# Score products in two half arrays, the last probabilities added by an accumulating DMA, and expert 0 begun block by block

### Which function is being tuned?

```python
# x: [2048, 128]; every stage gets a layer norm of x and is added to x
# layer 0: gated linear memory (not touched), then 8 experts, best 2 of each token
scores = softmax(x @ gate_w.T); top_scores, sel = top_k(scores, 2)
y = (silu(x_sorted @ w1[e]) * (x_sorted @ w3[e])) @ w2[e]      # width 256
out = zeros.at[tok_sorted].add(y * scores_sorted[:, None])
# layer 1: 16 query heads of 64, one shared key and value head of 64
q = (x @ Wq + bq).reshape(B, S, 16, 64); k = x @ Wk + bk; v = x @ Wv + bv
w = softmax(einsum("bshd,btd->bhst", q, k) / 8)
out = einsum("bhst,btd->bshd", w, v).reshape(B, S, 1024) @ Wo + bo
# then a feed-forward of width 512 with relu
```

### Which lines change?

Three parts.

1. Scores. The low query part (`qlow`) now lies in both partition halves, and a second key array `klh` holds the parts of `khl` with the halves exchanged (eight DMAs of 64 partitions, once). Each product has 64 rows; the two key tiles of a step use the two halves of the array and two banks. The maximum is added in even steps by a product of a constant (`ones16`) with `minus_max`, and in odd steps, as before, placed by ScalarE. The row of the maximum in `qlm` and its DMA, and GpSimd's copies of the keys into `kh1`, are gone.
2. Denominator. GpSimd adds 6 of the 7 further steps; step 8 is added to `acc` by a DMA that accumulates, issued by GpSimd. The fold is gone, and TensorE sums both halves of `acc`.
3. Experts. Expert 0 starts on block 0 while blocks 1 to 3 are being normalised, the gate products follow its sixth piece, the two best gates are found by two rounds of maximum and first place instead of by comparing all pairs, and the outputs of expert 0 go to four banks.

```diff
+        klh = sb("klh", [P, T], F16)
-        ADDS = STEPS - 1
+        ADDS = STEPS - 2
...
+            def swap_keys(b, half):
+                cols = slice(BT * b, BT * (b + 1))
+                sp.wait_ge((kh_ready, kl_ready)[half], b + 1)
+                sp.dma_start(klh[DK * (1 - half):DK * (2 - half), cols],
+                             khl[DK * half:DK * (half + 1), cols]).then_inc(keys_swapped, 16)
...
-            def fold(turn, c):
-                pool.wait_ge(pool_acc, turn * (HEADS * ADDS) + (c + 1) * ADDS)
-                nc.gpsimd.tensor_tensor(acc[:, c % 2, 0, :], acc[:, c % 2, 0, :], acc[:, c % 2, 1, :],
-                                        ALU.add).then_inc(folded, 1)
+            def add_last(turn, c):
+                pool.wait_ge(p_ready, turn * (HEADS * STEPS) + (c + 1) * STEPS)
+                pool.wait_ge(pool_acc, turn * (HEADS * ADDS) + (c + 1) * ADDS)
+                nc.gpsimd.tensor_tensor(turned[:, :], zero[:, :], zero[:, :], ALU.add)
+                pool.dma_start(acc[:, c % 2, :, :], pr[:, STEPS - 1, :, :], accum_op=ALU.add).then_inc(last_added, 16)
...
+                    if j == STEPS - 1:
+                        act.wait_ge(last_added, turn * (16 * HEADS) + 16 * c)
...
+            def first_expert():
+                transpose_xn(2, 0, 4)
+                transpose_xn(2, 1, 5)
+                pe.wait_ge(ew_in[0], 48)
+                pe.wait_ge(ew_split, 1)
+                for n in range(UP):
+                    if n % 2 == 0:
+                        pe.wait_ge(xlow_ready, n // 2 + 1)
+                    expert_up(0, n, 0)
+                    if n == 1:
+                        transpose_xn(2, 2, 6)
+                    if n == 3:
+                        transpose_xn(2, 3, 7)
+                    if n == 5:
+                        gates()
+                    if n % 2 == 0 and n > 0:
+                        expert_down(0, n // 2 - 1, 0, True)
...
+            def half_products(at, c, j, keys, queries, first=False, last=False, placed=False):
+                for a, cols in enumerate(key_tiles(j)):
+                    half = slice(DK * a, DK * (a + 1))
+                    done = mm(bank(at + a), keys[a][half, cols], queries[half, c % RING, :], start=first, stop=last,
+                              skip_group_check=placed)
+                return done
+
+            k_high, k_low = (khl, klh), (klh, khl)
...
-                for a, keys in enumerate(key_tiles(j)):
-                    mm(bank(a), khl[:, keys], qhh[:, slot, :], start=True, stop=False)
-                    if j == 0 and a == 0:
-                        pe.wait_ge(ql_ready, turn * HEADS + c + 1)
-                        pe.wait_ge(max_in[c % 2], turn * (8 * HEADS) + 16 * (c // 2 + 1))
-                    last = mm(bank(a), kh1[:, keys], qlm[:, slot, :], start=False, stop=True)
+                half_products(0, c, j, k_high, qhh, first=True)
+                half_products(0, c, j, k_low, qhh)
+                if j == 0:
+                    pe.wait_ge(low_doubled[c % 2], turn * (8 * HEADS) + 16 * (c // 2 + 1))
+                half_products(0, c, j, k_high, qlow)
+                if j == 0:
+                    pe.wait_ge(minus_in[c % 2], turn * (8 * HEADS) + 16 * (c // 2 + 1))
+                for a in range(2):
+                    half = slice(DK * a, DK * (a + 1))
+                    last = mm(bank(a), ones16[half, :], minus_max[half, c % 2, :], start=False, stop=True)
                 last.then_inc(st_ready, 1)
...
-                for a, keys in enumerate(key_tiles(j)):
-                    mm(bank(2 + a), khl[:, keys], qhh[:, c % RING, :], start=False, stop=False, skip_group_check=True)
+                half_products(2, c, j, k_high, qhh, placed=True)
+                half_products(2, c, j, k_low, qhh, placed=True)
...
-                mm(bank(2), kh1[0:DK, keys[0]], qlm[0:DK, slot, :], start=False, stop=True, skip_group_check=True)
-                mm(bank(3), khigh[DK:2 * DK, keys[1]], qlow[DK:2 * DK, slot, :], start=False, stop=True,
-                   skip_group_check=True).then_inc(st_ready, 1)
+                half_products(2, c, j, k_high, qlow, last=True, placed=True).then_inc(st_ready, 1)
...
-                pe.wait_ge(folded, turn * HEADS + c + 1)
-                sum_columns(c, [acc[:, c % 2, 0, :]])
+                pe.wait_ge(last_added, turn * (16 * HEADS) + 16 * (c + 1))
+                sum_columns(c, [acc[:, c % 2, a, :] for a in range(2)])
```

More of the change, by code:

```diff
@@ L84, in build @@
         ident16 = sb("ident16", [P, P], F16)
+        ones16 = sb("ones16", [P, P], F16)
         mask = sb("mask", [P, P])
@@ L90, in build @@
         minus_half = sb("minus_half", [P, NT])
-        earlier = sb("earlier", [P, EXPERTS, EXPERTS])
+        desc = sb("desc", [P, EXPERTS])
         wqkv = sb("wqkv", [P, 3 * P])
@@ L148, in build @@
         probs = sb("probs", [P, NT, EXPERTS])
-        cmp_gt = sb("cmp_gt", [P, NT, EXPERTS, EXPERTS])
-        cmp_eq = sb("cmp_eq", [P, NT, EXPERTS, EXPERTS])
-        rank = sb("rank", [P, NT, EXPERTS])
+        pick = sb("pick", [P, NT, EXPERTS])
+        first = sb("first", [P, NT, EXPERTS])
+        rest = sb("rest", [P, NT, EXPERTS])
         gatew = sb("gatew", [P, NT, EXPERTS])
         khl = sb("khl", [P, T], F16)
-        kh1 = sb("kh1", [DK + 1, T], F16)
         khh = sb("khh", [P, T], F16)
@@ L170, in build @@
         warm = sb("warm", [P, 1])
+        turned = sb("turned", [P, 1])
         cmax = sb("cmax", [P, 2, TPB, 2])
@@ L193, in build @@
          gt_psum, act1_ready, hid_ready, down_psum, down_added, kp_psum, khh_ready, kh_ready, kl_ready, vp_psum, v_copied, v_ready,
-         bo_added, q_psum, qh_ready, ql_ready, st_ready, p_ready, pv_done, pool_acc, folded, mx_ready, mx_free,
+         bo_added, q_psum, qh_ready, ql_ready, st_ready, p_ready, pv_done, pool_acc, mx_ready, mx_free,
          rowmax_ready, max_out, o_copied, o_added, den_psum, den_added, rden_ready, rden_out,
          share_in, spread, shifted, normed, pj_psum, ot_ready, tp_psum, wo_added, b2_added, ff_psum, ff_ready,
-         fo_psum, fo_added, y_out, klm_ones, wq_scaled, placed, khigh_in) = (sem(n) for n in """
+         fo_psum, fo_added, y_out, wq_scaled, placed, keys_swapped, last_added) = (sem(n) for n in """
             w_first w_in consts pool_step dve_step xn_ready xnT_psum xnT_ready var_ready rstd_ready ab_exp
@@ L210, in build @@
         q_doubled = [sem(f"q_doubled{b}") for b in range(2)]
-        max_in = [sem(f"max_in{b}") for b in range(2)]
         minus_in = [sem(f"minus_in{b}") for b in range(2)]
@@ L231, in build @@
         UP = 2 * NB
+        LOGITS = 6
+        DOWN0 = (4, 5, 7, LOGITS)
         NF = FF // P
-        ADDS = STEPS - 1
+        ADDS = STEPS - 2
         def attention(engine, head):
@@ L294, in _ @@
                                      ).then_inc(sub_in[b], 16)
-            sp.wait_ge(x_added, NB)
+            sp.wait_ge(qo_sbuf, SUB)
             def load_expert(e, s):
@@ L337, in double_low @@
                 sp.wait_ge(ql_ready, turn * HEADS + c + 1)
-                sp.dma_start(qlow[DK:2 * DK, c % RING, :], qlm[0:DK, c % RING, :]).then_inc(low_doubled[c % 2], 16)
+                sp.dma_start(qlow[DK:2 * DK, c % RING, :], qlow[0:DK, c % RING, :]).then_inc(low_doubled[c % 2], 16)
             def head(turn, c):
@@ L357, in place_max @@
                 sp.dma_start(minus_max[:, c % 2, :], maxima[0, :].partition_broadcast(P)).then_inc(minus_in[c % 2], 16)
-                sp.dma_start(qlm[DK:DK + 1, c % RING, :], maxima).then_inc(max_in[c % 2], 16)
             double_query(0, 0)
@@ L363, in _ @@
             double_low(0, 1)
-            for b in range(NB):
+            def swap_keys(b, half):
                 cols = slice(BT * b, BT * (b + 1))
-                sp.wait_ge(kh_ready, b + 1)
-                sp.dma_start(khigh[DK:2 * DK, cols], khl[0:DK, cols]).then_inc(khigh_in, 16)
+                sp.wait_ge((kh_ready, kl_ready)[half], b + 1)
+                sp.dma_start(klh[DK * (1 - half):DK * (2 - half), cols],
+                             khl[DK * half:DK * (half + 1), cols]).then_inc(keys_swapped, 16)
+            for b in range(2):
+                swap_keys(b, 0)
+                swap_keys(b, 1)
+            for b in range(2, NB):
+                swap_keys(b, 0)
             place_max(0, 0)
+            for b in range(2, NB):
+                swap_keys(b, 1)
             attention(sp, head)
@@ L402, in _ @@
             nc.gpsimd.memset(minus_half[:, :], -0.5)
[L404 to L407, removed]
+            nc.gpsimd.memset(ones16[:, :], MSPLIT / DK)
+            for e in range(EXPERTS):
+                last = nc.gpsimd.memset(desc[:, e:e + 1], float(EXPERTS - e))
+            last.then_inc(consts, 1)
             def rsqrt_rows(k, b):
@@ L464, in _ @@
                                             ALU.add).then_inc(a_ready, 1)
-            for b in range(NB):
-                rsqrt_rows(2, b)
```

(162 more changed lines are left out.)

18 lines of the change are left out of this document (4 added, 14 removed).

### Where does the old version spend its time?

The page is one execution under the profiler, slowest core; times in us unless marked ns, Lnnn a source line. Parts: engine busy times, 40 slices in busy tenths (PEclk is TensorE's granted clock), DMA queues, the critical chain, the costliest instruction groups (busy, mean ns, idle before and its releaser), DMA issues.

```text
span 1722.7 us, 28927 instructions
## 1 busy us (share of the span) xinstructions
PE 1602.0 (93%) x9896; PEld 690.3 (40%) x9896; DVE 1127.7 (65%) x1604; ACT 959.1 (56%) x1155; POOL 1337.7 (78%) x701
## 2 busy tenths in 40 slices
PE   3899988999799999999999999999999999999988
PEld 2798875666322222332232223223222322323336
DVE  6996565557666667666755776676677577677612
ACT  4000103333477776676666766676666676678752
POOL 5895223211499999999988998998899899899990
PEclk8999997999799999999999999999999999999999
DMA  2111101000100121112112111210210121111100
GB/s 79 37 24 29 40 21 28 20 18 11 24 13 13 16 41 16 17 14 38 14 16 39 16 16 13 41 13 13 40 16 13 15 42 17 13 24 27 16 4 25
DMA packets 60896, 40.16 MB, mean 23 GB/s; under 512 B 28720, under 2 KB 55888, under 8 KB 60752
## 3 DMA queue, kind: packets, MB, share of 16 engines
q1 hardware_dynamic: 60320, 38.10, 12.3%
q10 hardware_dynamic: 432, 0.21, 0.1%
HBM read 25.26 MB, written 4.37 MB: 17 GB/s over the span
## 4 chain that ended last, share of the span: by engine, by line
PE 64%; DVE 16%; issue 8%; DMA 6%; POOL 3%; ACT 3%; DVEq 0%; SPq 0%; POOLq 0%; ACTq 0%
PE ps L1377 20%; PE ps L1364 6%; DVE cmax L985 5%; PE ps L1325 4%; PE ps L1339 4%; PE ps L1263 3%; PE ps L1329 3%; DMA minus_max<-maxima 3%; DMA maxima<-m 3%; PE ps L1350 2%; POOL acc L524 2%; PE ps L1214 2%; PE ps L1156 2%; DVE osum L1006 2%; PE ps L1411 2%
## 5 line engine op out<-in xcount | busy, mean ns | idle before, releaser
L524 POOL TENSOR_TENSOR acc<-acc,pr 128x1024 f32<-128x1024 f32 x382 | 908.5, 2378 | 67.7 <-ACT pr L648 34.0
L985 DVE TENSOR_REDUCE cmax<-ps 128x1 f32<-128x1024 f32 x512 | 626.4, 1224 | 318.2 <-PE ps L1364 313.7
L648 ACT ACTIVATE pr<-ps 128x1024 f32<-128x1024 f32 x512 | 497.8, 1021 | 274.2 <-PE ps L1329 265.1
L1377 PE MATMUL ps<-pr,vt 128*64 128x512 f32 x2048 | 495.9, 604 | 11.5 <-DVE osum L1006 8.5
L658 ACT ACTIVATE ps<-minus_max 128x1024 f32<-128x1024 f16 x256 | 263.2, 1028 | 86.1 <-DMA minus_max<-maxima 79.4
L1364 PE MATMUL ps<-khh,qhh 64*128 64x512 f16 x1024 | 205.3, 397 | 35.8 <-DVE cmax L985 33.6
L1377 PEld LDWEIGHTS ps<-pr,vt 128*64 128x64 f32 x2048 | 129.3, 136 | 262.6 <-issue 223.3
L1325 PE MATMUL ps<-qhh,khl 128*128 128x512 f16 x512 | 198.0, 387 | 4.8 <-issue 4.8
L1329 PE MATMUL ps<-qlm,kh 65*128 65x512 f16 x512 | 196.0, 383 | 0.0
L524 POOL TENSOR_TENSOR acc<-pr 128x1024 f32<-128x1024 f32 x64 | 150.6, 2353 | 8.7 <-ACT pr L648 8.7
L1339 PE MATMUL ps<-qhh,khl 128*128 128x512 f16 x512 | 154.0, 382 | 3.5 <-ACT ps L658 3.0
(11 more groups left out here) (181 smaller groups left out, 1965.8 us busy)
## 6 DMA issues: line engine op xcount, KB each, us to landing
minus_max<-maxima SPq DMA_DIRECT2D x64, 128.0 KB, 3.9
share<-inverses SPq DMA_DIRECT2D x14, 512.0 KB, 5.9
qhh<-qhh SPq DMA_DIRECT2D x64, 64.0 KB, 1.9
qlow<-qlm SPq DMA_DIRECT2D x64, 64.0 KB, 1.9
scratch<-ukk SPq DMA_DIRECT2D x32, 96.0 KB, 1.9
sub<-scratch SPq DMA_DIRECT2D x64, 48.0 KB, 1.8
ew<-in_ew SPq DMA_DIRECT2D x24, 128.0 KB, 2.2
x<-in_x SPq DMA_DIRECT2D x4, 256.0 KB, 5.6
```

The lines of the kernel that those rows point to most:

```text
L524: nc.gpsimd.tensor_tensor(acc[:, c % 2, :, :], first, pr[:, j, :, :], ALU.add).then_inc(pool_acc, 1)
L648: nc.scalar.activation(pr[:, j, :, :], ps[:, 2 * (j % 2):2 * (j % 2) + 2, :], ACT.Exp).then_inc(p_ready, 1)
L985: V.tensor_reduce(cmax[:, c % 2, i // 2, i % 2:i % 2 + 1], ps[:, at:at + 2, :].rearrange("p b c -> p (b c)"), AX.X, ALU.max).then_inc(mx_f ...
L1377: last = mm(ps[DK * a:DK * (a + 1), OB, :], vt[:, t, :], pr[:, t // 2, a, :], start=(t < 2), stop=(t >= KT - 2))
```

### What were the times without the change?

| | |
|---|---|
| time, median of 3 runs | 1733.72 us (1733.39 to 1739.96) |
| the profiled execution | 1724.46 us, span 1722.7 us |
| TensorE busy | 1602.0 us (93%), 9896 products |
| GpSimd busy | 1337.7 us (78%) |
| VectorE, ScalarE busy | 1127.7 us (65%), 959.1 us (56%) |
| stretch 600 to 1000 us (attention) | TensorE 381.34 us busy, GpSimd 377.62 us, granted clock 1.00 |
| GpSimd addition of a step, 128x1024 (L524) | 2.38 us, 7 per head |
| GpSimd fold, 128x512 (L529) | 1.27 us, 1 per head |
| maxima to DRAM, and back to all partitions | 3.1 us and 3.9 us in the chain |

### What was predicted before the run?

TensorE and GpSimd were taken as almost always busy, with the chain of waits through TensorE. Net 0.3 us times 64 heads (19), tail 4 and expert 0 12 sum to 35 us: 1733.7 becomes 1698 us, range 1674 to 1722.

### Did it help?

Run time went up by 0.75%.

The change made the kernel slower: 1752.53 us (median of 5 runs, 1751.44 to 1752.80) against 1739.96 us for the kernel before on the same chip (5 runs, 1733.39 to 1741.27), a ratio of 1.0075 with a 95% interval of 1.0053 to 1.0096: 12.6 us, which is clear of the noise but under 1%. The profiled execution took 1751.44 us with a span of 1749.7 us, 27.0 us over the span of before.

A forecast was written before the change was run, and what follows sets the result against it.

The forecast's parts named there:

- The step that failed: In attention's denominators: the accumulating DMA of 512 KB was claimed to have most of a head to land; no separate size.
- The rival in the forecast: On GpSimd: DMA issue costs over 3.65 us or lands late, 0.5 us per head net, 1745 us; slower had chance 0.08.
- The half products: In attention scores on TensorE: pairs of halves save 0.24 us per quarter, 0.96 per head, of which 0.65 us counted.
- waits for VectorE: In attention on TensorE: waits for output additions and maxima keep part of the 0.96 us per head, leaving 0.65 us.
- The second half of the denominators: In each head's denominators on TensorE: summing two halves costs 0.36 us more, leaving a net gain of 0.3 us.
- The tail: At the end of attention: TensorE's 5.86 us wait on its last additions should shrink by 4 us.
- Expert 0: In the experts' start, 267.60 to 279.65: starting block by block with smaller gate operations should give back 12 us.

### Why was the prediction wrong?

The forecast was 1698 us (1674 to 1722), faster with a chance of 0.84. Measured: 1752.53 us against 1739.96 us, slower by 0.75%.

**The main cause is the accumulating DMA.** With this part alone put into the kernel before, the time rose to 1754.74 us from 1725.65 (ratio 1.0174); with this part alone taken out of the changed kernel, it fell to 1695.96 us (ratio 0.9838). By the two ratios to the kernel before (1.0075 and 0.9838) it costs the changed kernel 2.4%, some 42 us, and the other parts had gained 1.6%, 29.7 us. The spans give 57.5 us (1749.7 against 1692.2), but they compare two chips.

**The step that failed** was "the accumulating DMA of 512 KB has most of a head to land". It does land in time, after 4.6 us. What I did not ask is what else is on the DMA engines then. The reciprocals of eight heads go to DRAM and come back as two transfers of 512 KB, and just then the maxima of the next head have to go the same way. This happens in seven heads. In them the reciprocals took 4.2 to 5.6 us to DRAM for 2.2, their way back began that much later, and the 1 KB of the maxima took 4.85 us on average for 3.3 (6.27 us at the worst). The maxima are on TensorE's way, since the next head's scores cannot be finished without them, and the seven heads took 164.5 us for 139.5. With the DMA cut to 8 of 512 columns, order and waits kept, they took 141.4 us; with the whole DMA put alone into the kernel before, 166.5 us. So it is the bytes. In all the span fell by 38.3 us with the 8 columns and the ratio by 1.3%, some 23 us. Whether the bytes also cost the ordinary heads something is open: they took 979.9 us with them and 967.2 without, but on different chips, and in the kernel with the DMA alone no such cost shows. That the traffic of the DMA delays the maxima through the late reciprocals, and not in some other way, is read from the order in the traces; no run moved the reciprocals.

**The rival in the forecast** was a costly issue on GpSimd or a late landing that holds the exponentials, with 1745 us. The time was close, the mechanism was not: the issue took 0.90 us and GpSimd had time to spare (it waited 171.9 us for ScalarE between 600 and 1400 us, for 31.6 before). All waits of the exponentials for the array of the sums came to 3.1 us in the changed kernel.

**The half products** were sized about right per quarter of a head (forecast a gain of 0.24 us, measured 2.07 for 2.29 us), and that waits for VectorE would keep part of it was right too (TensorE waited 29.2 us for its maxima between 600 and 1400 us, for 19.3 before). With the DMA part undone and the two other parts kept, the 52 heads that follow neither the first head of a group of eight nor a loop jump take 950.3 us for 979.1, 0.55 us per head, where I had counted 0.65.

**The second half of the denominators** (TensorE sums two halves where GpSimd had folded them) was a term that was mis-sized in two ways. In the chain it costs 0.21 us per head (0.57 for 0.36), less than the 0.36 us I took. But with it and without the fold, and without any DMA, the 52 ordinary heads took 967.8 us for 950.3, 0.34 us per head, which the forecast's 0.36 hits by luck. How the part above 0.21 comes about was not tested. TensorE's waits for VectorE's maxima are 29.4 us there and 17.3 us with the fold, between 600 and 1400 us. And VectorE's scaling of the outputs, which reads two arrays in SBUF, took a median of 2.48 us there and 1.69 us with the fold. The fold alone does not decide that, as it was 2.52 us in the kernel before, which folds too. The Trainium skill, "GPSIMD Engine Reference", section "Key points", says that GpSimd shares its SBUF interfaces with VectorE and gets in the way of VectorE instructions with two SBUF inputs; the trace fits that: in the kernel with the DMA undone the 28 operations took from 0.68 to 2.72 us, and the longest, started at 810.39 us, ended 0.55 us after the GpSimd addition that ran from 810.22 to 812.56 us.

**The loop jump** was not in the forecast at all. TensorE's program goes over the heads in a loop of 16 and jumps back twice. With the half products and the doubled denominators TensorE stops twice behind a jump, 3.29 and 2.91 us where it stopped once for 2.59 us. The two heads with a jump took 53.5 us without any DMA from GpSimd against 43.2 us with the shorter code: 10.3 us. The Trainium skill, "Runtime: NRT & Kernel Launch", section "Instruction fetch mechanics", says that instructions are streamed in blocks and that a taken branch to a block that is not at hand has to wait for its fetch. That agrees with the gap behind the jump in every kernel here; that the second gap is the next block of a longer loop is my reading of it, and no run here shows the fetch itself.

**The tail** was right in kind and forecast too small: TensorE's wait of 5.86 us is gone whole, and the stretch behind the last full heads is 7.3 us shorter for my 4 us.

**Expert 0** was over-sized: forecast 12 us, measured 5.1 us up to the first product of the keys (419.66 for 424.76), of which 2.5 are left at the first denominators (4.3 with the DMA part undone). The first output product of expert 0 does come 13.8 us earlier (267.87 for 281.65). But I had read 12 us between two VectorE rows as idle time of TensorE, and it made fifteen products in it, from 269.47 to 275.78, and stood still for 1.90 and 4.62 us. In the new order it is still held up later, for 2.32 us before 289.39:

```profile
277.52 3.63 PE L1304 MATMUL ps<-gate,xnT 128*128 128x8 f32 x32
...
289.39 3.65 PE L1317 MATMUL ps<-ew,hidT 128*128 128x128 f32 x16 [2.32 <-DVE hidT L940]
```

The sum between the two traces, in us: up to the first denominators -2.5, the seven heads with the late maxima +25.0, the two with a jump +11.1, the 52 others +0.8, tail -7.3, in all +27.1 for 27.0 between the spans. The "+0.8" hides three large terms: -28.8 with the DMA undone, then +16.9 when the doubled denominators and a DMA of 8 columns come in, then +12.7 to the changed kernel, which has all bytes and ran on another chip. On one chip, by the medians of the runs, the change cost 12.6 us.

### What carries over to other kernels?

An addition moved from a busy engine to a DMA isn't free because the DMA lands in time: look for the small transfers on the critical path that run at the same moment (here 1 KB of maxima, 3.3 us became 4.85 us on average). Placing the big one away from them would be the next thing to try; no run here did. Test each part of a change by itself: here two parts gained 29.7 us and the third lost some 42. Compare times on the same chip: the kernel before took 1720.45, 1725.65 and 1739.96 us on three occasions, and the difference between these is larger than what the whole change did. And where products are cut in two inside a loop, count the instructions too, as every taken jump may pay for them.

### What did the runs show that I had not expected?

TensorE stops for 2.3 to 2.6 us behind a loop jump with the shorter loop bodies (2.8 and 2.9 us with the accumulating DMA put alone into the kernel before), and with the longest one for 2.7 to 3.4 us plus 2.4 to 2.9 us; in the changed kernel, with the big DMA, the second stop was 4.3 and 4.5 us. GpSimd with 96% busy time (770 of 800 us) gave the fastest kernel of all, and taking work from it without a DMA (no fold, two halves on TensorE) made the kernel slower, from a ratio of 0.9838 to one of 0.9960. The traces have 17.4 us of this in the ordinary heads, 10.3 us in the two with a jump and 7.5 us elsewhere, against 11.7 us gained at the tail, so taking 1.27 us per head from the busiest engine did not pay for 0.2 us more per head on TensorE's way and the longer code.
